# Attention scores of four heads as one TensorE step over both partition halves and two PSUM banks

## The chip, the cores and the metric

The program runs on one core of one Trainium2 chip. The metric is the device time of one execution in microseconds (us), taken as the median of several runs. The five engines of the core run their own instruction streams and meet at semaphores: TensorE (PE in the rows; its weight loads are PEld), VectorE (DVE), ScalarE (ACT), GpSimd (POOL) and SyncE (SP), which issues the DMAs here.

## The reference

The model is a stack of four residual blocks on x of 16 batches x 512 tokens x 128 channels. The change touches the first block, attention with 16 heads of width 64; the block `b` is an attention across heads, and the two `ffn` blocks are mixtures of 16 experts (for query, key, value and output) around a causal attention over the 512 tokens.

```python
x = x + attn_a(layernorm(x))
x = x + ffn(layernorm(x))
x = x + attn_b(layernorm(x))
x = x + ffn(layernorm(x))

def attn_a(X):                                                 # T = 512 tokens
    Q, K, V, R = X @ Wq + bq, X @ Wk, X @ Wv, X @ Wr + br      # 16 heads, dq = 64
    valid = (d >= 0) & (d < 128)                               # d = t - p: a window of 128 keys
    extra = einsum('bhtn,ntp->bhtp', R, where(valid, b_nd[:, d], 0))
    logits = einsum('bhtd,bhpd->bhtp', Q, K) / sqrt(64) + where(valid, 0, -1e9) + extra
    return (softmax(logits) @ V) @ Wproj + bproj
```

Because the window is 128 keys, a tile of 128 query tokens sees its own tile of keys and the one before it.

## The kernel before, in words

**Stages.** A pass of the kernel's loop works on several batches at once, each in another stage: `Q` and `A` (first attention) on batch i, `R` (routing of the first ffn) on i-1, `F1` (first ffn) on i-2, `B` (second attention) and `F2` (second ffn) on i-3. Three passes fill this pipeline, a hardware loop runs 13 full passes (i = 3 to 15), and four shorter passes drain it.

**Units of the first attention.** The scores are made per unit: unit u is query tile t = u // 8 and a pair of heads p = u % 8. `heads(u)` (line 33) gives the two heads; both are even for an even u and both odd for an odd u. Head `h` lies in partitions 64 * (h % 2) to 64 * (h % 2) + 63 of QT and KT, so the two matmuls of an even unit read partitions 0 to 63 and those of an odd unit partitions 64 to 127. In the trace they are the `64*128` matmuls of line 1322. Tile 0 has 128 keys per head, tiles 1 to 3 have 256. An f32 matmul is two MATMUL instructions in the trace, so one unit is four.

**Steps of one unit.** `("A", "s", u)`: TensorE writes both heads' scores into bank S0 (u even) or S1 (u odd) (line 1322); VectorE adds the bias tile E, writes the logits to L[:, u % LOGITS] and takes the row maximum (line 1120), and negates it (line 1126); ScalarE takes the exponential in place (line 875). `("A", "t", u)`: TensorE transposes the probabilities into bank TP (line 1330), ScalarE copies them to PT (line 811). `("A", "o", u)`: TensorE multiplies them by V into bank OV (line 1341). After four units VectorE divides by the sums into AO (line 1132) and `pt` transposes that (line 1351, bank S0 or S1); after eight `pp` projects (lines 1356 and 1358). `g` makes the relative bias of a tile (line 1300, again in S0 or S1), which SP sends through memory into E. LOGITS = 3 is the number of units whose logits are kept.

**What sets the order.** There is no dynamic order. `in_order` (from line 311) is a list planner: it takes the steps of all stages, each with estimated times per engine from `parts`, dependencies from `needs`, and bank rules from `takes`, `banks_of` and `frees`, adds preferences from a table, and writes one fixed sequence for each engine. TensorE therefore does everything in the written order and waits in front of a step that is not ready. Any change of a cost or a dependency may move steps anywhere in the pass.

**Other names in the rows.** Line 1260 is the expert matmuls (`bank_X<-FPT,wf`), the QKV projections (`a_xT,wqkv`) and the projection R of stage Q (`a_xT,wr`); line 1376 broadcasts an expert's routing weight; lines 1401, 1409 and 1415 are the attention inside F1 and F2; line 1364 and line 1370 are the routing's logits and transposed weights; line 999 normalizes (a_xn for stage Q, QT for stage B); lines 655 and 792 are stage B's products on GpSimd; line 1288 transposes a_xn.

## Time and profile before

| | us |
|---|---|
| median of 3 runs | 4788.49 (4788.12 to 4805.43) |
| span of the profiled execution | 4788.0 |
| TensorE matmul busy | 4176.3 (87%) |
| VectorE busy | 2793.2 (58%) |
| ScalarE busy | 2305.4 (48%) |
| GpSimd busy | 1753.6 (37%) |
| passes of the loop, from copy to copy of res_r | 280.0 to 286.3 |
| matmuls of line 1322, busy | 535.5 (2048 instructions) |

The first row of the trace starts at 0 and the last ends at 4788.0, so the profiled execution's span and the median of the runs are half a microsecond apart, and no time lies around the span. Shares of busy time are averages over the whole program. The loop's passes look alike, so one of them (1424.2 to 1704.3 us) is read closely below; times in the rows are counted from the start of the span.

### The profile page before, as it was taken

Reading aid. Unit: us, or ns where it says so; the run is one execution under the profiler, and the core shown is the slowest. Engines: PE = TensorE matmul, PEld = TensorE weight load, DVE = VectorE, ACT = ScalarE, POOL = GpSimd, SP = SyncE. Lnnn points to the kernel's source line nnn. Section 1 sums busy time; section 2 is a strip of 40 time slices with the busy share of each in tenths; the row PEclk is TensorE's granted clock in tenths of the full one; section 3 lists DMA queues with packets and bytes.
Section 4 is the critical chain, followed back from the end, with each engine's and each line's share of the span. In section 5 each row is a group of like instructions: output and inputs, shape, how many; then the busy total and the mean of one; then the engine's idle time right before and its main releaser. Section 6 shows DMA issues by size and latency. Waiting matters only on the chain.

```text
span 4788.0 us, 70489 instructions
## 1 busy us (share of the span) xinstructions
PE 4176.3 (87%) x20450; PEld 2490.9 (52%) x20450; DVE 2793.2 (58%) x7551; ACT 2305.4 (48%) x5485; POOL 1753.6 (37%) x1444
## 2 busy tenths in 40 slices
PE   3889989799898989989898998989899898987677
PEld 1755646456464645646364564636456463553333
DVE  2233575656657575665757566575656757564665
ACT  3455545364564536455453545645454553633233
POOL 1001252524415252341625235162523416253663
PEclk9779989899898989989898998989899898987778
DMA  5231112011120201112020211202011120100000
GB/s 165 73 99 54 64 40 69 16 58 41 40 72 31 74 15 63 42 40 72 27 69 17 67 45 40 69 29 67 19 61 51 40 69 30 57 26 1 3 0 5
DMA packets 183846, 229.93 MB, mean 48 GB/s; under 512 B 14739, under 2 KB 163598, under 8 KB 166030
## 3 DMA queue, kind: packets, MB, share of 16 engines
q1 hardware_dynamic: 174990, 220.77, 14.0%
q10 hardware_dynamic: 8448, 4.20, 0.3%
q8 instruction: 198, 3.24, 0.3%
q14 instruction: 210, 1.72, 0.1%
HBM read 145.25 MB, written 79.69 MB: 47 GB/s over the span
## 4 chain that ended last, share of the span: by engine, by line
PE 63%; DVE 15%; issue 8%; POOL 6%; ACT 6%; SPq 1%; DMA 0%; POOLq 0%; DVEq 0%; ACTq 0%
PE bank_X L1260 19%; PE bank_S L1322 9%; PE bank_OV L1341 8%; PE bank_TP L1330 4%; PE bank_X L1376 4%; PE bank_TP L1358 3%; PE bank_S L1260 3%; POOL FPT L778 2%; DVE a_xn L999 2%; DVE KT L992 2%; DVE RT L1109 2%; DVE xs L1165 2%; ACT L L875 2%; ACT FPT L811 1%; PE bank_S L1351 1%
## 5 line engine op out<-in xcount | busy, mean ns | idle before, releaser
L778 POOL TENSOR_TENSOR FPT<-xs,FPT 128x512 f16<-128x512 f32 x768 | 929.0, 1214 | 2074.3 <-ACT FPT L811 2073.2
L1260 PE MATMUL bank_X<-FPT,wf 128*128 128x512 f16 x6144 | 1571.3, 394 | 60.3 <-POOL FPT L778 48.2
L811 ACT ACTIVATE FPT<-xs 128x512 f16<-128x512 f32 x1024 | 633.6, 628 | 1042.8 <-DVE xs L1165 1038.9
L1260 PEld LDWEIGHTS bank_X<-FPT,wf 128*128 128x128 f16 x6144 | 605.8, 102 | 830.6 <-issue 130.3
L1165 DVE TENSOR_TENSOR xs<-bank_X,f_xT 128x512 f32<-128x512 f32 x512 | 353.0, 689 | 522.7 <-PE bank_X L1376 506.3
L1120 DVE CUSTOM_DVE_ANT_0 L<-bank_S,E 128x256 f32<-128x256 f32 (+1 forms) x1024 | 359.5, 388 | 467.2 <-PE bank_S L1322 439.2
L875 ACT ACTIVATE L<-L,nmx 128x256 f32<-128x256 f32 (+1 forms) x1024 | 483.1, 476 | 237.1 <-DVE nmx L1126 236.3
L1322 PE MATMUL bank_S<-KT,QT 64*128 64x256 f32 (+1 forms) x2048 | 535.5, 400 | 25.5 <-DVE mx L1120 13.2
L1341 PEld LDWEIGHTS bank_OV<-V,PT 128*128 128x128 f32 x3584 | 490.2, 206 | 53.7 <-issue 19.8
L1341 PE MATMUL bank_OV<-V,PT 128*128 128x64 f32 x3584 | 505.1, 286 | 3.5 <-ACT PT L811 3.5
L1376 PE MATMUL bank_X<-rwT,select 128*128 128x512 bf16 x1024 | 410.6, 405 | 53.4 <-DVE xs L1165 47.3
L1322 PEld LDWEIGHTS bank_S<-KT,QT 64*128 64x128 f32 x2048 | 332.4, 203 | 155.0 <-issue 95.6
L792 POOL TENSOR_TENSOR QT<-KT,V 128x1024 f32<-128x1024 f32 x128 | 367.2, 2891 | 93.1 <-DVE KT L992 93.1
L1165 DVE TENSOR_TENSOR xs<-bank_X,aoT 128x512 f32<-128x512 f32 x512 | 336.9, 684 | 79.3 <-PE bank_X L1376 59.5
L811 ACT ACTIVATE PT<-bank_TP 128x512 f32<-128x512 f32 (+1 forms) x512 | 275.3, 538 | 204.2 <-PE bank_TP L1330 202.2
L1330 PE MATMUL bank_TP<-ident,L 128*128 128x128 f32 x1792 | 313.2, 294 | 26.6 <-ACT L L875 15.3
L1330 PEld LDWEIGHTS bank_TP<-ident,L 128*128 128x128 f32 x1792 | 218.3, 153 | 84.4 <-issue 49.8
L1171 DVE TENSOR_TENSOR FPT<-xs,FPT 128x512 f16<-128x512 f32 x256 | 204.1, 797 | 55.3 <-ACT FPT L811 50.7
L1376 PEld LDWEIGHTS bank_X<-rwT,select 128*128 128x128 bf16 x1024 | 107.5, 105 | 227.9 <-DVE xs L1165 117.8
L811 ACT ACTIVATE G<-bank_S 128x512 f32<-128x512 f32 x256 | 148.4, 591 | 101.7 <-PE bank_S L1300 96.4
L875 ACT ACTIVATION_READ_ACCUMULATOR L<-L,nmx 128x1 f32 x1024 | 196.7, 192 | 0.0
L655 POOL TENSOR_TENSOR V<-QT 128x1024 f32<-128x1024 f32 x64 | 181.4, 2834 | 4.5 <-POOL QT L762 4.1
(193 smaller groups left out, 5218.4 us busy)
## 6 DMA issues: line engine op xcount, KB each, us to landing
E<-bias_scratch SPq DMA_DIRECT2D x128, 1024.0 KB, 4.8
bias_scratch<-G SPq DMA_DIRECT2D x128, 512.0 KB, 4.5
bias_scratch<-E SPq DMA_DIRECT2D x8, 1024.0 KB, 10.7
res_a<-in_L_attn_a_X SPq DMA_DIRECT2D x16, 256.0 KB, 2.9
out<-res_y ACTq DMA_DIRECT2D x16, 256.0 KB, 5.2
V<-in_L_attn_a_Wq SPq DMA_DIRECT2D x1, 512.0 KB
V<-in_L_attn_a_Wk SPq DMA_DIRECT2D x1, 512.0 KB
V<-in_L_attn_a_Wv SPq DMA_DIRECT2D x1, 512.0 KB
```

The costliest lines, as they stand in the source:

```text
L778: v.tensor_tensor(out=xparts[:, e % 4, 1], in0=xs[:, e % 4], in1=xparts[:, e % 4, 0], op=ALU.subtract).then_inc(lo_pool[g].sem, 1)
L792: v.tensor_tensor(out=W2[:, half * 1024:half * 1024 + 1024].rearrange("p (h d g) -> p h d g", d=DB, g=HB), in0=pb[:, t, half * 128:half * ...
L811: return v.activation(dst, src, ACT.Copy, scale=scale)
L875: i = v.activation(L[:, u % LOGITS, h, lo:], L[:, u % LOGITS, h, lo:], ACT.Exp, bias=nmx[:, u % LOGITS, h:h + 1], accum_out=sums[:, t % 2, ...
L1120: i = v.tensor_tensor_reduce(out=L[:, u % LOGITS, h, lo:], in0=bank[n][:, h * 2 * P + lo:(h + 1) * 2 * P], in1=E[:, p // 4, head % 8, lo:] ...
L1165: v.tensor_tensor(out=xs[:, e % 4], in0=filled_bank(bank_of(s))[:, :], in1=(f_xT if phase == "qkv" else aoT)[:, :], op=ALU.mult).then_inc( ...
L1171: v.tensor_tensor(out=xparts[:, e % 4, 1], in0=xs[:, e % 4], in1=xparts[:, e % 4, 0], op=ALU.subtract).then_inc(lo_dve[g].sem, 1)
L1260: last = mm(to, w(i), xv(j), start=start and n == 0, stop=stop and n == 2)
L1322: i = mm(to[:, h * 2 * P + lo:(h + 1) * 2 * P], QT[part, head // 2, cols(t)], KT[part, head // 2, max(t - 1, 0) * P:(t + 1) * P], start=Tr ...
L1330: i = trp(to[:, cols(n)], L[:, u % LOGITS, h, cols(c)], ident[:, :])
L1341: i = mm(bank["OV"][:, head % 8 * DQ:(head % 8 + 1) * DQ], PT[:, u % 2, h * len(keys) + n, :], V[:, kt, head * DQ:(head + 1) * DQ], start= ...
L1376: mm(clear(bank_of(s))[:, :], select[:, s[3], :], rwT[:, :], start=True, stop=True).then_inc(full[g][bank_of(s)].sem, 1)
```

## The change

Two units, 2k and 2k + 1, become one TensorE step `("A", "ss", k)`: four matmuls that alternate between the partition halves and between the banks S0 and S1 (head 0 of the even unit, head 0 of the odd unit, head 1 of the even unit, head 1 of the odd unit). VectorE's and ScalarE's parts stay per unit (`("A", "s", u)` without a TensorE part). The new step needs both banks, and the transposes of the units up to 2k + 1 - LOGITS; LOGITS grows from 3 to 4 (L, mx and nmx get a fourth place). In the planner a pair costs TensorE 1.1 (0.6 in tile 0) where two units cost 2 x 0.85. Line numbers after the edit are higher by 6 up to line 1315 and by 9 behind the new step.

```diff
--- before.py
+++ after.py
@@ -37,7 +37,7 @@
     return [p // 2 * 4 + p % 2 + 2 * h for h in range(2)]
 
 
-LOGITS = 3
+LOGITS = 4
 
 
 
@@ -50,8 +50,8 @@
     s = list(PROLOGUE)
     for u in range(U + 2):
         t, p = divmod(u, HP)
-        if u < U:
-            s.append(("A", "s", u))
+        if u < U and u % 2 == 0:
+            s += [("A", "ss", u // 2), ("A", "s", u), ("A", "s", u + 1)]
         if 1 <= u <= U:
             s.append(("A", "t", u - 1))
         if u >= 2:
@@ -173,7 +173,9 @@
     if k == "g":
         return [("pe", .22), ("act", .5)]
     if k == "s":
-        return [("pe", .85), ("dve", .95), ("act", .65)]
+        return [("dve", .95), ("act", .65)]
+    if k == "ss":
+        return [("pe", 1.1 if s[2] >= HP // 2 else .6)]
     if k == "o":
         return [("pe", .43)] + [("dve", .8)] * (s[2] % 4 == 3)
     if k == "pp":
@@ -225,10 +227,12 @@
     elif k == "g":
         half = s[2] * 4 + s[3]
         return [(("Q", "r", s[3]), 0)] + [(g_step(*divmod(half - 1, 4)), 4.5)] * (s[3] % 2 == 0 and half > 0)
+    elif k == "ss":
+        last = 2 * s[2] + 1 - LOGITS
+        return [(("A", "v", 3, 1), 0)] + [(("A", "t", last), 0)] * (last >= 0)
     elif k == "s":
         t, p = divmod(s[2], HP)
-        n = [(("A", "v", 3, 1), 0), (g_step(t, p // 4 * 2 + 1), 10)]
-        n += [(("A", "t", s[2] - LOGITS), 0)] * (s[2] >= LOGITS)
+        n = [(("A", "ss", s[2] // 2), 0), (g_step(t, p // 4 * 2 + 1), 10)]
         return n + ([(("A", "s", (t - 1) * HP + p // 4 * 4 + 3), 4.5)] if t else [])
     elif k == "t":
         n = [("A", "s", s[2])] + [("A", "o", s[2] - 2)] * (s[2] >= 2)
@@ -274,13 +278,15 @@
 
 def frees(s):
 
-    return 1 if s[1] in ("s", "bc", "sc", "gl", "bp") else len(parts(s)) - 1
+    return 0 if s[1] == "s" else 1 if s[1] in ("bc", "sc", "gl", "bp") else len(parts(s)) - 1
 
 
 def takes(s):
 
     if s[1] == "mm" and s[3] == 0:
         return ["X0", "X1", "X2"] if s[2] == "qkv" else ["X1"]
+    if s[1] == "ss":
+        return ["S0", "S1"]
     if s[1] == "o" and s[2] % 4 == 0:
         return ["OV"]
     return [] if s[1] in ("o", "qkve", "oe") else banks_of(s)
@@ -291,7 +297,7 @@
     stage, k = s[:2]
     engine = parts(s)[n][0]
     if engine == "pe":
-        return engine, stage in "QAB", "b" if k in ("bo", "br") else k if k in ("s", "o", "t", "pp", "pt", "bc", "mm", "sc", "tp") else ""
+        return engine, stage in "QAB", "b" if k in ("bo", "br") else k if k in ("ss", "o", "t", "pp", "pt", "bc", "mm", "sc", "tp") else ""
     if engine == "dve" and stage not in "AB":
         return engine, stage in "QAB", "lo" if k == "bc" and n == 3 else ""
     return engine, stage in "QAB", "" if engine == "pool" and k not in ("bv", "bq") else k
@@ -1309,19 +1315,22 @@
                         t, h = s[2:]
                         three(clear(bank_of(s))[:, :], lambda i: a_xT[:, i, cols(t)],
                               lambda i: wqkv[:, 2, i, h * TOK:(h + 1) * TOK]).then_inc(full[g][bank_of(s)].sem, 1)
-                    elif k == "s":
-                        u = s[2]
-                        t = u // HP
-                        if u == 0:
+                    elif k == "ss":
+                        pair = [2 * s[2], 2 * s[2] + 1]
+                        t = pair[0] // HP
+                        if s[2] == 0:
                             ready("A", "v", NT - 1, 1)
-                        n = bank_of(s)
-                        to = clear(n)
+                        to = [clear(bank_of(("A", "s", u)), ("A", "s", u)) for u in pair]
                         lo = 0 if t else P
-                        for h, head in enumerate(heads(u)):
-                            part = slice(head % 2 * DQ, head % 2 * DQ + DQ)
-                            i = mm(to[:, h * 2 * P + lo:(h + 1) * 2 * P], QT[part, head // 2, cols(t)],
-                                   KT[part, head // 2, max(t - 1, 0) * P:(t + 1) * P], start=True, stop=True)
-                        i.then_inc(full[g][n].sem, 1)
+                        for h in range(2):
+                            for u, into in zip(pair, to):
+                                head = heads(u)[h]
+                                part = slice(head % 2 * DQ, head % 2 * DQ + DQ)
+                                i = mm(into[:, h * 2 * P + lo:(h + 1) * 2 * P], QT[part, head // 2, cols(t)],
+                                       KT[part, head // 2, max(t - 1, 0) * P:(t + 1) * P], start=True, stop=True)
+                                if h == 1:
+                                    done = full[g][bank_of(("A", "s", u))]
+                                    i.then_inc(done.sem, 1)
                     elif k == "t":
                         u = s[2]
                         pe.wait_ge(probs.sem, probs.at(b, u))
```

What the planner makes of it, in the loop. **TensorE, third tile of queries to fourth, around the routing of stage R** (`KT,QT` are scores, `ident,L` transposed probabilities, `V,PT` the product with V). Before:

```order
L1322 MATMUL bank_S1<-KT,QT 128x256 x2
L1341 MATMUL bank_OV<-V,PT 128x64 x4
L1322 MATMUL bank_S0<-KT,QT 128x256 x2
L1280 REGISTER_ALU
L1330 MATMUL bank_TP<-ident,L 128x128 x4
L1341 MATMUL bank_OV<-V,PT 128x64 x4
L1280 REGISTER_ALU
L1322 MATMUL bank_S1<-KT,QT 128x256 x2
```

After:

```order
L1350 MATMUL bank_OV<-V,PT 128x64 x4
L1286 REGISTER_ALU
L1339 MATMUL bank_TP<-ident,L 128x128 x4
L1286 REGISTER_ALU
L1329 MATMUL bank_S0<-KT,QT 128x256
L1329 MATMUL bank_S1<-KT,QT 128x256
L1329 MATMUL bank_S0<-KT,QT 128x256
L1329 MATMUL bank_S1<-KT,QT 128x256
L1350 MATMUL bank_OV<-V,PT 128x64 x4
```

Where a single unit's scores stood ahead of each transposition or two, all of two units stand together, alternating between S0 and S1, once for every two transpositions.

**TensorE, where stage Q enters the pass** (`ident,a_xn` transposes the normalized input, `a_xT,wr` projects it, `FPT,wf` into X0, X1, X2 are the last experts of F1). Before:

```order
L1260 MATMUL bank_X0<-FPT,wf 128x512 x3
L1260 MATMUL bank_X1<-FPT,wf 128x512 x3
L1284 REGISTER_ALU
L1278 REGISTER_ALU
L1288 MATMUL bank_S1<-ident,a_xn 128x128 x4
L1260 MATMUL bank_X2<-FPT,wf 128x512 x3
L1270 ISA
L1260 MATMUL bank_S0<-a_xT,wr 128x512 x3
L1260 MATMUL bank_S1<-a_xT,wr 128x512 x3
```

After:

```order
L1294 MATMUL bank_S1<-ident,a_xn 128x128 x4
L1266 MATMUL bank_X1<-FPT,wf 128x512 x3
L1266 MATMUL bank_X2<-FPT,wf 128x512 x3
L1391 REGISTER_ALU
L1266 MATMUL bank_X0<-FPT,wf 128x512 x3
L1276 ISA
L1266 MATMUL bank_S0<-a_xT,wr 128x512 x3
L1266 MATMUL bank_S1<-a_xT,wr 128x512 x3
L1266 MATMUL bank_X1<-FPT,wf 128x512 x3
L1266 MATMUL bank_X2<-FPT,wf 128x512 x3
```

The transposition of a_xn stood ahead of the last part of the last expert; now it stands ahead of the last five parts (14's second and third and all three of expert 15), two of which also stand behind the first two projections.

**VectorE at the same place** (`KT<-V` is a reduction of stage B, `a_xn<-res_a` the normalization of stage Q, `a_xT<-bank_S1` the low part of its transposition). Before:

```order
L991 TENSOR_TENSOR KT<-KT,QT 128x256
L992 TENSOR_REDUCE KT<-V 128x128
L594 REGISTER_ALU
L992 TENSOR_REDUCE QT<-KT 128x16
L1219 RECIPROCAL QT<-QT 128x16
L999 TENSOR_SCALAR a_xn<-res_a,ln_a 128x128 x4
L992 TENSOR_REDUCE KT<-V 128x128
L946 SCALAR_TENSOR_TENSOR a_xT<-bank_S1,a_xT 128x512
```

After:

```order
L997 TENSOR_TENSOR KT<-KT,QT 128x256
L1005 TENSOR_SCALAR a_xn<-res_a,ln_a 128x128 x4
L998 TENSOR_REDUCE KT<-V 128x128
L600 REGISTER_ALU
L998 TENSOR_REDUCE QT<-KT 128x16
L1225 RECIPROCAL QT<-QT 128x16
L952 SCALAR_TENSOR_TENSOR a_xT<-bank_S1,a_xT 128x512
```

The normalization moved ahead of a reduction of stage B and of two small operations. On GpSimd its square root moved with it, ahead of the low part of expert 14.

## Rows read from the trace of the kernel before

**Rows 1.** The page, part 1: busy time of each engine.
```profile
PE 4176.3 (87%) x20450; PEld 2490.9 (52%) x20450; DVE 2793.2 (58%) x7551; ACT 2305.4 (48%) x5485; POOL 1753.6 (37%) x1444
```
**Rows 2.** Stretches of one pass: busy time by engine, TensorE's granted clock, DMA.
```profile
core 0: us, PE busy (x) PEld busy (x) DVE busy (x) ACT busy (x) POOL busy (x), PEclk, DMA share, GB/s
...
1600.00:1650.00 50.00, 49.28 (x287) 33.60 (x285) 33.34 (x106) 37.67 (x107) 8.90 (x8) 1.00 0.29 96
1650.00:1704.00 54.00, 51.89 (x340) 42.40 (x338) 31.75 (x136) 29.44 (x83) 7.50 (x9) 0.97 0.20 65
sum 280.00, PE 254.15 PEld 152.24 DVE 174.31 ACT 142.62 POOL 108.62; mean PE 25.41 PEld 15.22 DVE 17.43 ACT 14.26 POOL 10.86
```
**Rows 3.** TensorE's longest waits in that pass: us, times, longest.
```profile
PE bank_S L1288 <- DVE a_xn L999: 6.4, 1, 6.4
PE bank_X L1409 <- ACT xs L811: 4.5, 3, 1.7
```
**Rows 4.** The same stretches' view for line 1322 alone, whole pass.
```profile
1424.20:1704.30 280.10, 32.87 (x128) 20.39 (x128) 0.91 0.15 48
```
**Rows 5.** Timeline of TensorE: start, us, line, tiles, count; clock at full rate.
```profile
1645.20 1.00 PE L1341 MATMUL bank_OV<-V,PT 128*128 128x64 f32 x8
1646.05 0.81 PE L1260 MATMUL bank_X<-FPT,wf 128*128 128x512 f16 x3
...
1656.86 1.13 PE L1322 MATMUL bank_S<-KT,QT 64*128 64x256 f32 x4
1657.92 1.10 PE L1341 MATMUL bank_OV<-V,PT 128*128 128x64 f32 x8
1658.95 1.13 PE L1322 MATMUL bank_S<-KT,QT 64*128 64x256 f32 x4
```
**Rows 6.** Timeline, third pass: two units' scores that happen to be neighbours, full clock.
```profile
504.77 1.14 PE L1322 MATMUL bank_S<-KT,QT 64*128 64x256 f32 x8
505.84 1.10 PE L1341 MATMUL bank_OV<-V,PT 128*128 128x64 f32 x8
```
**Rows 7.** Timeline, first pass, half clock: two neighbours, then one unit alone.
```profile
126.24 2.27 PE L1322 MATMUL bank_S<-KT,QT 64*128 64x256 f32 x8
...
132.45 2.07 PE L1322 MATMUL bank_S<-KT,QT 64*128 64x256 f32 x4
```
**Rows 8.** Timeline of the pass where the first tile's scores begin.
```profile
1547.35 0.72 PE L1322 MATMUL bank_S<-KT,QT 64*128 64x128 f32 x8 [0.76 <-ACT V L811]
1548.95 0.71 PE L1322 MATMUL bank_S<-KT,QT 64*128 64x128 f32 x4 [0.88 <-DVE mx L1120]
1550.14 0.43 PE L1330 MATMUL bank_TP<-ident,L 128*128 128x128 f32 x2 [0.48 <-ACT L L875]
```
**Rows 9.** Timeline near the pass's end: one unit's scores, maximum and exponential.
```profile
1687.85 1.13 PE L1322 MATMUL bank_S<-KT,QT 64*128 64x256 f32 x4
...
1689.16 0.42 DVE L1120 CUSTOM_DVE_ANT_0 L<-bank_S,E 128x256 f32<-128x256 f32 x1 [0.28 <-PE bank_S L1322]
...
1689.97 0.17 DVE L1126 TENSOR_SCALAR nmx<-mx 128x2 f32<-128x2 f32 x1
...
1694.05 0.51 ACT L875 ACTIVATE L<-L,nmx 128x256 f32<-128x256 f32 x1
```
**Rows 10.** Timeline: normalizations on VectorE, and GpSimd beside the second.
```profile
1430.41 1.11 DVE L999 TENSOR_SCALAR QT<-res_y,QT 128x128 f32<-128x128 f32 x4
...
1473.60 8.46 DVE L999 TENSOR_SCALAR a_xn<-res_a,ln_a 128x128 f32<-128x128 f32 x4
...
1476.50 5.48 POOL L792 TENSOR_TENSOR QT<-KT,V 128x1024 f32<-128x1024 f32 x2
```
**Rows 11.** Stretches as in rows 2: the first pass, and the routing near the end.
```profile
118.00:150.00 32.00, 30.86 (x116) 24.77 (x115) 8.02 (x42) 14.10 (x45) 0.00 (x0) 0.50 0.35 122
...
1670.20:1688.90 18.70, 18.70 (x127) 15.62 (x126) 14.11 (x67) 10.42 (x33) 0.00 (x0) 1.00 0.21 75
```
**Rows 12.** The page, part 6: a DMA's line, count, size and us to landing.
```profile
E<-bias_scratch SPq DMA_DIRECT2D x128, 1024.0 KB, 4.8
```

## The prediction

> **What bounds the kernel now.** I read the page's busy times first: TensorE is busy 87% of the span, no other engine over 58% [rows 1]. An average hides stages, so the second view is one pass of the loop in stretches [rows 2]: of 280.0 us TensorE is busy 254.15, and from 1600 to 1704, where nearly all the wide scores lie, it is busy 101 of 104 us, while VectorE has 65 and ScalarE 67. There the pass goes as fast as TensorE's written sequence. The third view, TensorE's waits, says where its other 26 us go: the two longest entries are stage Q's normalized input and the exponentials of F1's attention [rows 3], both ahead of this region. The fourth is what the change edits: line 1322 is busy 32.87 us of a pass, 128 instructions for 32 units [rows 4].
>
> **What one unit costs.** In the timeline at full clock a wide unit (tiles 1 to 3) starts at 1656.86 and the next step at 1657.92: 1.06 us. The eight matmuls of line 1341 take 0.85 us to the next start among full-height work (1645.20 to 1646.05) and 1.03 between two units (1657.92 to 1658.95), so going into and out of a score step costs 0.18 more [rows 5]. A unit costs 1.24 us of TensorE.
>
> **What a pair costs.** The trace holds the answer already, since the old order sometimes puts two units side by side. In the third pass eight instructions start at 504.77 and the next step at 505.84: 1.07 us, the price of one unit [rows 6]. At half clock two units take 2.27 us and one 2.07 [rows 7]. In tile 0 eight take 0.72 and four 0.71 [rows 8]. The two units lie in different partition halves and different banks, and TensorE runs them at the same time, even in the old order, where a unit's two matmuls follow one another. So I price the alternating pair as such a neighbour pair, 1.07 + 0.18 us.
>
> The Trainium skill speaks against a full doubling: TensorE: Matmul & The Clock Gate, Part 3, "Measured speedup vs the span model", has four row tiles at 3.07 times one, not 4. An estimate from that page would be 1.54 times for two tiles, which adds some 0.26 us to a pair and 3 us to a pass. The trace does not agree: its pair streams as fast as one unit, and the measurement decides.
>
> **The sum for a pass of the loop.** (1) Tiles 1 to 3 hold 24 units. In the loop's old order they stand apart, in 24 steps; in the new one they are 12. Each pair saves 2 x 1.24 - 1.25 = 1.23 us, twelve of them 14.8 us, all where TensorE is busy.
> (2) Tile 0: units 0 and 1, and 6 and 7, were neighbours already. Units 2 to 5 become two steps. Unit 2 used to run inside the wait for the first exponential, between 1548.95 and 1550.14 [rows 8], so taking it away there gains nothing, and of three exposed steps of about 1.1 us (half of the 2.27 and 2.07 of rows 7, for half the keys) two are left: 1.0 us.
> (3) New waits. A pair delivers two units at once to engines that take them one by one. From a unit's start to VectorE's first maximum is 1.31 us, to the negated maximum's end 2.29 [rows 9]; ScalarE's two exponentials are 0.51 each plus the sums, about 1.1, so a first unit can be transposed 3.4 us after the pair's start and the second about 1 us later. The new order puts 2.6 to 4.3 us of other TensorE steps between a pair's end and its first transposition in the last tile, just enough. Two places are tight: the pair needs both banks, so behind a `pt` it waits for ScalarE's copy (about 0.5 us for one pair of the last tile); and the routing of stage R has its 27 small VectorE operations between lines 1364 and 1370, where VectorE is busy 14.11 of 18.70 us [rows 11] and the new sequence leaves it about 15.6. I take 2 us; bounds 0 and 6 (a wait of 0.5 us ahead of each of the twelve pairs).
> (4) Moved steps around stage Q. TensorE now waits for a_xn with five expert parts still to do, where it had one. Before, a_xn took 8.46 us for four operations, against 1.11 for the same four elsewhere, and it ended with GpSimd's products (1476.50 plus 5.48) [rows 10]: each operation seems to wait for a GpSimd one. Three operations earlier it meets two short GpSimd operations first, which ends it about 2.8 us sooner; but the five parts of three matmuls, about 0.65 us at full and 1.3 at half clock, come behind it, F1's query and key arrive some 3 us later, and the projections of stage Q are interleaved with F1's attention, where their VectorE part meets GpSimd too. Bounds: 2.8 us gained, 6.5 lost (five parts at half clock). I take 2.5 lost, since F1's attention is the chain that the waits name behind it [rows 3].
> Sum: 14.8 + 1.0 - 2.0 - 2.5 = 11.3 us of 280, and 13 passes give 147 us.
>
> **The first three passes.** They hold three batches' scores too. There TensorE ran at half clock for long stretches (118 to 150: granted 0.50, busy 30.86 of 32) [rows 11], where a pair would save over 2 us, but several pairs were neighbours already, and denser scores may let the clock stay low longer. I take 7 us each, 21 in all; bounds 0 and 45. The four draining passes have no scores: 0.
>
> L's fourth place and the planner's other moves issue nothing new. VectorE's and ScalarE's instructions are the same in number and size, and the DMAs too; the bias for a half tile comes through two transfers one behind the other, the second 4.8 us to landing [rows 12] and the first much like it, and about 12 us of TensorE's steps still lie between the last `g` and the pair that needs it, so it stays hidden; without that cover it would cost 2 us a pass.
>
> 4788.0 - 147 - 21 = 4620 us.
>
> **The rivals.**
> - *Full gain.* Waits (3) near nothing and (4) a small gain: 15.8 + 1 = 17 us a pass, 221 + 21: about 4545. For it: the planner leaves 2.6 us or more before each transposition. Against: (4).
> - *The softmax chain takes the place of TensorE.* Everything at its bad bound: 15.8 - 6 - 6.5 = 3.3 a pass, 43 us and nothing from the first passes: about 4745. Against: in the last 54 us VectorE has 31.75 and ScalarE 29.44 [rows 2], so both keep slack even in 46.
> - *The change does not do what it says.* If alternating between halves and banks costs what it hides (a pair at twice a unit), nothing is saved and (3) and (4) stay: 4788 + 13 x 4.5, at worst about 4845; if only part of it is lost, about no change. Against: rows 6 and 7, though their order is not the new one.
> - *Slower: the clock.* The first pass shows TensorE at half clock through 32 us of scores, transpositions and products while 96% busy [rows 11]; the same kind of work runs at 0.97 in the last 54 us of a loop pass [rows 2]. The pair shortens the streaming in this stretch, and a new wait early in it could let the granted clock fall to 1.2 GHz and stay there to the pass's end. About 38 us would become 70: 32 lost against 11.3 gained, 21 a pass, about 4788 + 270 = 5060. It decides from 11 us lost, a third of the stretch at half clock. The Trainium skill says that too little activity puts the clock back to half (TensorE: Matmul & The Clock Gate, Part 1); rows 2 and 11 show both levels for this work.
>
> **How the numbers follow.** Forecast 4620, its own range 4560 to 4710: 0.68. Full gain (below 4560): 0.10. Softmax chain (4710 to 4764): 0.10. About no change, from the third rival's milder half: 0.05. Slower, from its bad half or the clock: 0.07. A difference of 0.5%, 24 us, is about what a measurement of this kernel can tell from no change; faster by more is the sum of the first three, 0.88. The range, 4545 to 4745, reaches from the full gain to the bad bounds and leaves out the last 12 in 100 and the ends of the two beside the forecast.
>
> **What the new profile should show.** The score matmuls (line 1329 in the new numbering) in rows of x8, 1.07 us to the next start at full clock, busy about 18 us a pass instead of 32.87. Passes of about 269 us instead of 280 to 286. TensorE busy near 254 - 15 = 239 a pass, VectorE and ScalarE unchanged in sum. Its wait for a_xn shorter, its waits for line 1109 and for F1's exponentials longer. The granted clock still near 1 in the last 50 us of a pass. The prediction is wrong if a pair takes more than about 1.3 us, if TensorE's waits for ScalarE (lines 875 and 811) grow by over 5 us a pass, or if the clock falls there.

## The result, and the profile after

| | before | changed |
|---|---|---|
| median, us | 4782.5 (20 runs) | 4804.7 (20 runs) |
| span of the profiled execution, us | 4788.0 | 4812.7 |
| ratio, 95% interval | 1 | 1.0047 (1.0034 to 1.0059) |
| TensorE busy, us | 4176.3 | 4006.7 |
| score matmuls busy, us | 535.5 | 307.9 |

The forecast of 4620 us was wrong, and the time lies above its range of 4545 to 4745. What the change is about did happen: the score matmuls are busy 228 us less, and TensorE as a whole 170 us less, since its other steps are busy 58 us longer. The kernel is 0.5% slower all the same.

The page of the changed kernel, parts 1 and 5 (busy us, mean ns | idle before and what ended it); compare [rows 1]:
```profile
PE 4006.7 (83%) x20450; PEld 2394.6 (50%) x20450; DVE 2802.3 (58%) x7551; ACT 2314.7 (48%) x5485; POOL 1743.0 (36%) x1444
...
L1339 PE MATMUL bank_TP<-ident,L 128*128 128x128 f32 x1792 | 322.6, 302 | 74.5 <-ACT L L881 50.5
...
L1329 PE MATMUL bank_S<-KT,QT 64*128 64x256 f32 (+1 forms) x2048 | 307.9, 427 | 21.4 <-ACT V L817 13.2
...
L1306 PE MATMUL bank_S<-bfun,RT 128*128 128x512 f16 x256 | 109.0, 436 | 81.7 <-DVE RT L1115 81.2
```
The instructions are as many as before, but TensorE waits longer: in the whole trace it waited 15.3 us for exponentials ahead of transpositions before and 50.5 now, and 5.2 us for RT (stage Q's projection, whose low part is VectorE's) ahead of `g` and 81.2 now.

**One pass against [rows 2 to 4].** Line 1329 alone over a pass, and TensorE's longest waits in it (us, times, longest):
```profile
1414.95:1697.00 282.05, 18.39 (x128) 11.70 (x128) 0.90 0.14 48
```
```profile
PE bank_S L1306 <- DVE RT L1115: 6.0, 2, 5.4
PE bank_S L1294 <- DVE a_xn L1005: 5.5, 1, 5.5
PE bank_X L1266 <- POOL FPT L784: 5.0, 4, 1.8
PE bank_S L1266 <- DVE RT L1115: 4.2, 2, 2.6
PE bank_X L1385 <- DVE xs L1171: 3.9, 7, 1.2
PE bank_S L1360 <- DVE AO L1138: 3.3, 3, 1.3
```
The scores take 18.39 us of the pass where they took 32.87, as forecast (18). The pass takes 282.05, not 269; it is one of the shorter ones, and the mean over the 13 passes is 285.2 where it was 281.8.

**Front and back.** From here on I cut each of the 13 loop passes in two: the *front* runs from the copy of res_r to the first scores (stage Q, projections, the end of F1), the *back* from there to the next copy. One pass in these two stretches, before and changed (us, busy us of each engine, then TensorE's granted clock):
```profile
1424.24:1547.35 123.11, 101.94 (x416) 47.85 (x417) 89.12 (x163) 53.84 (x99) 73.75 (x56) 0.87 0.09 29
1547.35:1704.27 156.92, 152.21 (x862) 104.38 (x862) 85.22 (x310) 88.77 (x243) 34.86 (x32) 0.95 0.19 63
```
```profile
1414.95:1543.04 128.09, 100.64 (x417) 49.03 (x417) 93.47 (x161) 54.59 (x99) 72.76 (x56) 0.87 0.08 28
1543.04:1697.00 153.96, 140.94 (x863) 96.78 (x864) 82.55 (x311) 89.20 (x243) 35.13 (x32) 0.93 0.19 64
```
And the sum of all 13 backs, before and changed (stretches, then busy us):
```profile
sum 2039.88, PE 1979.62 PEld 1357.24 DVE 1107.65 ACT 1154.67 POOL 453.32; mean PE 152.28 PEld 104.40 DVE 85.20 ACT 88.82 POOL 34.87
```
```profile
sum 2036.94, PE 1864.19 PEld 1289.18 DVE 1082.76 ACT 1158.65 POOL 454.34; mean PE 143.40 PEld 99.17 DVE 83.29 ACT 89.13 POOL 34.95
```
A back took 156.9 us and takes 156.7; TensorE stood still in it for (2039.88 - 1979.62) / 13 = 4.6 us and now for 13.3. The clock's records give the third number, the part of a back at half clock: 17.1 us before, 28.0 now. What is left when idle time and half of the half-clock time are taken off a back I call its *work*, an estimate of TensorE's steps at full rate: 156.9 - 4.6 - 8.6 = 143.7 before, 156.7 - 13.3 - 14.0 = 129.4 now. (The part of the idle time that lies at half clock is taken off one and a half times; that blurs the work by a microsecond or two. A comparison further down gives 0.4 us in place of 0.5 for each microsecond at half clock; with that the work falls by 13.3 instead of 14.3, and the clock costs 4.4 instead of 5.4.)

So the ledger of a pass, which adds up by the way it is made, is: work 14.3 less, idle time 8.7 more, clock 5.4 more, front 3.6 more (124.9 to 128.5). The sum is +3.4 us, and 13 of them are 44. The third copy of res_r, which ends the three passes that fill the pipeline, comes at 556.3 instead of 576.7, so these gained 20.4; the four draining passes lost 0.9. That is 44.2 - 20.4 + 0.9 = 24.7, the whole difference of the spans.

### The profile page after: what moved, and what is told of

The parts are those of the page before. It is cut to its first block, busy times and chain, and to the rows that moved or that the text cites. A ratio compares the mean times of both kernels' runs of the same rounds, so it can differ in the third digit from the quotient of the medians.

```text
span 4812.7 us, 70519 instructions
## 1 busy us (share of the span) xinstructions
PE 4006.7 (83%) x20450; PEld 2394.6 (50%) x20450; DVE 2802.3 (58%) x7551; ACT 2314.7 (48%) x5485; POOL 1743.0 (36%) x1444
## 4 chain that ended last, share of the span: by engine, by line
PE 59%; DVE 16%; issue 9%; ACT 6%; POOL 6%; DMA 2%; SPq 1%; POOLq 0%; DVEq 0%; ACTq 0%
PE bank_X L1266 20%; PE bank_OV L1350 6%; PE bank_S L1329 5%; PE bank_X L1385 4%; PE bank_TP L1339 4%; PE bank_TP L1367 3%; PE bank_S L1266 3%; POOL FPT L784 2%; DVE KT L998 2%; ACT L L881 2%; PE bank_X L1424 2%; DVE L L1126 2%; DVE xs L1171 2%; DVE a_xn L1005 2%; PE bank_S L1360 1%
## 5 line engine op out<-in xcount | busy, mean ns | idle before, releaser
L784 POOL TENSOR_TENSOR FPT<-xs,FPT 128x512 f16<-128x512 f32 x768 | 909.1, 1187 | 2001.8 <-ACT FPT L817 2000.8
L1350 PEld LDWEIGHTS bank_OV<-V,PT 128*128 128x128 f32 x3584 | 511.0, 214 | 47.7 <-issue 24.4
L1350 PE MATMUL bank_OV<-V,PT 128*128 128x64 f32 x3584 | 523.7, 294 | 2.4 <-DVE AO L1138 2.0
L1339 PE MATMUL bank_TP<-ident,L 128*128 128x128 f32 x1792 | 322.6, 302 | 74.5 <-ACT L L881 50.5
L1329 PE MATMUL bank_S<-KT,QT 64*128 64x256 f32 (+1 forms) x2048 | 307.9, 427 | 21.4 <-ACT V L817 13.2
L1339 PEld LDWEIGHTS bank_TP<-ident,L 128*128 128x128 f32 x1792 | 233.9, 160 | 125.3 <-issue 57.5
L1329 PEld LDWEIGHTS bank_S<-KT,QT 64*128 64x128 f32 x2048 | 194.3, 218 | 107.7 <-issue 75.5
L1306 PE MATMUL bank_S<-bfun,RT 128*128 128x512 f16 x256 | 109.0, 436 | 81.7 <-DVE RT L1115 81.2
## 6 DMA issues: line engine op xcount, KB each, us to landing
bias_scratch<-E SPq DMA_DIRECT2D x8, 1024.0 KB, 10.7
```

The costliest lines, as they stand in the source:

```text
L784: v.tensor_tensor(out=xparts[:, e % 4, 1], in0=xs[:, e % 4], in1=xparts[:, e % 4, 0], op=ALU.subtract).then_inc(lo_pool[g].sem, 1)
L1329: i = mm(into[:, h * 2 * P + lo:(h + 1) * 2 * P], QT[part, head // 2, cols(t)], KT[part, head // 2, max(t - 1, 0) * P:(t + 1) * P], start= ...
L1339: i = trp(to[:, cols(n)], L[:, u % LOGITS, h, cols(c)], ident[:, :])
L1350: i = mm(bank["OV"][:, head % 8 * DQ:(head % 8 + 1) * DQ], PT[:, u % 2, h * len(keys) + n, :], V[:, kt, head * DQ:(head + 1) * DQ], start= ...
```

## The experiments

All figures of this table but time and ratio are means over the 13 passes of the profiled run. The ratio is to the kernel before, run on the same chip beside it. That kernel's own median lies between 4777 and 4793 us from one set of rounds to another, so two rows of different sets compare by their ratios; differences of medians blur by some 10 us.

| kernel | us | ratio (95%) | front | back | idle | half clock | work |
|---|---|---|---|---|---|---|---|
| before | 4782 | 1 | 124.9 | 156.9 | 4.6 | 17.1 | 143.7 |
| changed | 4805 | 1.005 | 128.5 | 156.7 | 13.3 | 28.0 | 129.4 |
| front_old_back_new | 4757 | 0.994 (.991-.996) | 127.1 | 153.9 | 13.7 | 22.6 | 128.9 |
| front_new_back_old | 4851 | 1.013 (1.010-1.016) | 129.4 | 157.4 | 5.8 | 18.2 | 142.6 |
| unit_by_unit | 4802 | 1.003 (1.001-1.006) | 128.4 | 154.9 | 14.1 | 24.4 | 128.6 |
| same_half | 5049 | 1.055 (1.052-1.058) | 129.1 | 170.3 | 11.1 | 40.2 | 139.1 |
| kept_order | 4863 | 1.019 (1.016-1.022) | 124.2 | 162.7 | 20.4 | 26.5 | 129.0 |
| kept_order_second | 5237 | 1.097 (1.094-1.100) | 124.2 | 187.4 | 33.5 | 53.4 | 127.2 |
| ring_four_alone | 4817 | 1.009 (1.006-1.011) | 125.3 | 158.8 | 7.1 | 18.6 | 142.4 |
| old_price | 4745 | 0.994 (.992-.996) | 122.1 | 158.8 | 16.1 | 30.4 | 127.5 |
| kept_order_own_bank | 4930 | 1.029 (1.026-1.032) | 125.2 | 166.1 | 19.3 | 32.4 | 130.6 |
| changed_own_bank | 4746 | 0.991 (.988-.993) | 125.7 | 152.0 | 10.7 | 24.0 | 129.3 |
| old_price_own_bank | 4822 | 1.007 (1.005-1.009) | 126.4 | 156.9 | 15.8 | 25.1 | 128.6 |
| old_price_ring_five | 4702 | 0.981 (.978-.983) | 122.3 | 155.2 | 13.6 | 26.7 | 128.2 |
| short_softmax_changed | 4697 | 0.984 (.981-.986) | 128.9 | 149.3 | 10.3 | 20.2 | 128.9 |
| short_softmax_old | 4733 | 0.990 (.987-.993) | 125.5 | 154.8 | 3.9 | 14.7 | 143.6 |
| changed_ring_five | 4719 | 0.987 (.985-.990) | 127.9 | 149.8 | 13.2 | 15.4 | 128.9 |
| own_bank_ring_five | 4688 | 0.979 (.976-.981) | 127.2 | 147.4 | 9.8 | 14.6 | 130.4 |
| longer_ways_changed | 4623 | 0.966 (.964-.968) | 123.8 | 149.3 | 12.0 | 14.9 | 129.9 |
| longer_ways_ring_five | 4723 | 0.987 (.985-.990) | 125.9 | 151.5 | 12.3 | 20.8 | 128.8 |

### Which half of the pass lost it

The planner is asked for both orders in each full pass, and the sequences of TensorE, VectorE and ScalarE are spliced at their first step of scores. GpSimd keeps the front's order through the whole pass. The main lines of front_old_back_new (the other kernel has True and False exchanged):

```diff
+    first, then = plan(stages, False), plan(stages, True)
...
+    for e in ("pe", "dve", "act"):
+        i, j = starts_at(first[e]), starts_at(then[e])
...
+        out[e] = first[e][:i] + then[e][j:]
+    out["pool"] = first["pool"]
```

> In the full passes every engine follows the old order up to its first step of scores and the new order (with pairs) from there on; the ring is four, the first three passes have the new order. Theory 1 (the two halves of a pass add up: the new front costs 5 us a pass more than the old, the new back 3 us less): 13 x 3 = 39 and the first passes' 20 less than the old kernel's 4782, about 4723. Rival 2 (the score region is held by something that pairs do not shorten, so that whatever the front gives back is waited for in the back): no more than the first passes' 20 us, 4762 or later. Rival 3 (the forecast's own sum, 14 us a pass saved in the back once the front is the old one): about 4590.

> The reverse: new order up to the first step of scores, then the old order with single units; the first three passes have the old order. Theory 1 (the halves add up): 13 x 5 us lost in front and nothing gained, 4782 + 65, about 4847. Rival 2 (a late front is caught up in the back): within 15 us of 4782.

The new front ahead of the old back cost 1.3%, 60 us of 4793 (the kernel before in those rounds), as theory 1 said (65). The old front ahead of the new back gained 0.6%, 30 us, where theory 1 wanted 59 and rival 2 at most 20; some 27 of them are the first passes (third copy at 549.3 instead of 576.7). Rival 3, the forecast's own sum, fell: with the old front the back still idles 13.7 us. Its front takes 127.1 us, though its order is the old one; that it begins behind another back may be why, which no run shows. So the halves don't quite add up, and the front is the smaller part of the miss.

### Is the pair's saving real

```diff
-                        for h in range(2):
-                            for u, into in zip(pair, to):
+                        for u, into in zip(pair, to):
+                            for h in range(2):
```

> The changed kernel, but the pair's four matmuls run head 0 and head 1 of the even unit, then those of the odd unit, without alternation. Theory (two neighbouring row halves run together whatever the order, as the old kernel's neighbours at 504.77 did): line 1329 busy near 308 us and the time within 5 us of 4805. Rival (without alternation only the middle two matmuls overlap): a pair of tiles 1 to 3 takes 1.6 us instead of 1.07, busy near 420, and up to 12 x 0.5 us a pass, 80 us, later.

```diff
-                                part = slice(head % 2 * DQ, head % 2 * DQ + DQ)
+                                part = slice(0, DQ)
```

> The changed kernel, but both units of a pair read partitions 0 to 63, so that the odd unit's scores are those of the even heads and the two units cannot run together; a pair streams twice as long, all else and the written order stay. Rival 1 (TensorE's streaming still sets the pace of the new order): 12 x 1.06 and 4 x 0.7 us a pass longer, 15.5 x 16 = about 250 us, 5050. Theory (in the new order a large part of the pair's saving falls into waits for VectorE and ScalarE): well under half of that, 4830 to 4920.

Part 5 of the page, first unit_by_unit, then same_half:
```profile
L1329 PE MATMUL bank_S<-KT,QT 64*128 64x256 f32 (+1 forms) x2048 | 299.7, 416 | 21.6 <-ACT V L817 13.2
```
```profile
L1329 PE MATMUL bank_S<-KT,QT 64*128 64x256 f32 (+1 forms) x2048 | 538.9, 413 | 19.9 <-ACT V L817 13.2
```
Without the alternation the scores are busy 299.7 us and the time is the same within the intervals (ratios 1.003 and 1.005): neighbours in two halves run together whatever the order. In one half they are busy 538.9, as the old kernel's 535.5 were, so the overlap is what saves. Taking it away cost 244 us, and my theory that waits would soak up well over half fell; the rival's 5050 was met. But not term by term: of the 13.6 us by which a back is longer, 9.7 are work and 6.1 are clock (40.2 us at half instead of 28.0), while 2.2 less are idle. So longer steps of TensorE are not hidden in its waits, and the exact 5050 is in part luck.

The new order without the overlap is a kernel of 5049 us, where the old one, with scores as busy, takes 4793 in the same rounds: that is what joining and reordering cost where the overlap doesn't pay for them. And it idles 11.1 us in a back, though its TensorE has as many microseconds of scores as the old kernel's: most of the new idle time isn't there because TensorE became faster.

### The old order with pairs

The planner orders single units; every step keeps its place by planned time, as far as the needs of the pairs allow, and the pair asks for the place of its first unit (or, in the second kernel, its second):

```diff
+    def place(p):
+        s, n = p
+        if s[:2] == ("A", "ss"):
+            return old[("A", "s", 2 * s[2] + SECOND), 0] - SECOND * 0.01
+        return old[s, n + (s[:2] == ("A", "s"))]
```

> Pairs and a ring of four, but in the old kernel's order: the planner orders single units as before, and each pair then stands where its first unit stood, or just behind what it needs. Beside the scores 4 steps of TensorE's and 4 of ScalarE's stand elsewhere than in the old kernel, none of VectorE's or GpSimd's, where the changed kernel moved 76, 73 and 53. Theory (the pair saves what its rows say, and the new sequence of the other steps gives it back): TensorE idle in the back of a pass stays near the old 5 us instead of 13, the pass takes 269 to 273 us, and the kernel 4610 to 4680. Rival (scores that come two at a time make waits and half clock in any order, since VectorE and ScalarE take them one by one): idle in the back grows to 10 us or more here too, and the kernel takes over 4740.

> The same, but a pair stands where its second unit stood, so that its first unit's scores come later than in the old order. Theory: the old order left some slack behind a unit's scores, and the kernel is within 30 us of the one with the pair at its first unit's place. Rival (the distance from scores to transposition is what decides): the transpositions wait, 1 us for each of 12 pairs, 150 us later than the other.

Both theories fell, and the first run's rival (idle time of 10 us or more in any order, over 4740 us) was borne out. With hardly anything else moved the kernel is 1.9% slower, and with the pair at its second unit's place 9.7%: the back idles 20.4 and 33.5 us. The second kernel takes 374 us more than the first, far beyond its rival's 150. TensorE's timeline in a back of kept_order:
```profile
1608.19 0.38 PE L1367 MATMUL bank_S<-bfun,RT 128*128 128x512 f16 x1
1608.77 0.65 PE L1413 MATMUL bank_TP<-ident,L 128*128 128x128 f32 x4 [0.21 <-ACT L L942]
1610.93 2.08 PE L1403 MATMUL bank_S<-KT,QT 64*128 64x256 f32 x8 [1.51 <-ACT G L878]
1612.94 0.90 PE L1492 MATMUL bank_X<-ident,xs 128*128 128x128 f32 x3
1613.64 0.91 PE L1424 MATMUL bank_OV<-V,PT 128*128 128x64 f32 x4
1615.57 0.66 PE L1434 MATMUL bank_S<-ident,AO 128*128 128x128 f32 x4 [1.02 <-DVE AO L1199]
```
The pair waits 1.51 us for ScalarE's copy of `g` out of one of its two banks. A single unit needs one bank alone, and in the old kernel's whole trace no step of scores waits for that copy. The same in this kernel's list of waits (us, times, longest), with those for VectorE to have read a score bank, ahead of pt and ahead of pairs:
```profile
PE bank_S L1403 <- ACT G L878: 66.2, 64, 1.5
...
PE bank_S L1434 <- DVE mx L1187: 42.0, 42, 1.8
...
PE bank_S L1403 <- DVE mx L1187: 32.3, 27, 1.6
```

### The ring alone, and the planner's price

```diff
-LOGITS = 3
+LOGITS = 4
```

> The old kernel with LOGITS = 4 and single units; the planner, given the freedom, moves 66 steps of TensorE's, 21 of VectorE's and 35 of ScalarE's. Theory (each new sequence of this planner costs something, since its preferences were set for the old one): 0 to 60 us slower than 4782. Rival (the ring gives the softmax slack): faster by 10 to 40.

```diff
-        return [("pe", 1.1 if s[2] >= HP // 2 else .6)]
+        return [("pe", 1.7)]
```

> The changed kernel with one number of the planner changed: a pair costs it 1.7 on TensorE, as two units did, instead of 1.1 (0.6 in tile 0). Theory (the low price lets the planner set what follows a pair closer than VectorE and ScalarE can answer): idle in the back falls from 13 to about 8 us, and the kernel takes 20 to 60 us less than the changed one's 4805. Rival (the price decides little; it is the pair's two banks and its needs that reshuffle the rest): within 20 us of 4805.

The ring of four with single units costs 0.9%, as its theory said (0 to 60 us), by the order that the planner makes of it. The price took 59 us off by the medians and 51 by the ratios, as the theory said, but not for its reason: the back idles more (16.1, not 8), and the gain is in front (122.1 instead of 128.5) and in the first passes (third copy at 541.9 instead of 556.3).

### A bank of their own for g and pt

```diff
+        if PAIRS and k in ("g", "pt"):
+            return ["TP"]
```

(PAIRS is True in these kernels.)

> The kernel with pairs in the old order, but g and pt write bank TP, which t and pp already share, and no longer the score banks S0 and S1; TP's uses then follow one another in a fixed order, for which 18 of TensorE's and 17 of ScalarE's steps move. Theory (a pair takes both score banks away at once, so each g and pt behind it waits for VectorE to read them, and each pair behind a g or pt for the copy: 140 us of waits in the trace of the kept order): idle in the back falls from 20 us to under 12, and the kernel takes 4863 less 13 x 8 or more, under 4760. Rival (the waits come from the softmax chain's length and only change their name): within 30 us of 4863.

> The changed kernel with g and pt in bank TP; the planner orders anew. Theory of the banks: its idle in the back holds 3.35 us a pass ahead of pt; with that gone and shorter half clock behind it, 4 to 8 us a pass, 4805 less 50 to 100. Rival (a new sequence of the planner moves the time by its own tens of us whatever the banks do): anywhere within 60 us of 4805, with waits of other names.

> The kernel with the old price for a pair (4745 us), with g and pt in bank TP. Theory of the banks: 2.2 us a pass ahead of pt and what clock they cost, 4690 to 4715. Rival (TP, where eight transpositions of a tile wait for ScalarE's copies, becomes the place of the wait): 4745 or later.

The theory of the banks was not borne out as the general cause. In the kept order the waits for the score banks shrink, and waits for TP take their place (idle 19.3, the kernel 1% slower still, outside the theory's range and the rival's). The changed kernel gains 1.4% (58 us by the medians, 68 by the ratios, in the theory's range of 50 to 100 and at the edge of the rival's 60), with 2.6 us less idle, though its first three passes take 38 us longer. The old price's kernel loses 1.3%. Of three orders one gained. The bank wait of the timeline above is real, but it is one of several that stand behind one another.

### A ring of five

```diff
-LOGITS = 4
+LOGITS = 5
```

> The kernel with the old price, with LOGITS = 5: a pair need only wait for the transposition five units back. Theory (the ring of four does not hold the pair; banks and the softmax chain do): within 20 us of 4745. Rival (the ring does, through the 7.4 us a pass that TensorE waits for exponentials): 30 us or more faster.

> The changed kernel with LOGITS = 5 and nothing else. Theory R (a ring of four ties each pair to a transposition only three units back, so pairs are sent late or what they wait for is late): as much off as the fifth place took off the kernel with the old price (44 us), 4750 to 4775. Rival (that gain was the luck of one sequence): between 4780 and 4850.

> The changed kernel with g and pt in bank TP (4746 us) and LOGITS = 5. Theory R: 30 to 50 us less than 4746, and with that the fastest of all. Rival: within 25 us of 4746.

The fifth place took 0.012 to 0.018 off the ratio in all three, more than the intervals (44, 85 and 58 us); theory R stands, and twice gained more than it said, while my theory ahead of the first of them (within 20 us) fell. In the changed kernel the back's idle time is the same (13.2 against 13.3), and what is less is the time at half clock, 15.4 us against 28.0, and with it the back by 6.9 us. So the ring of four was a hindrance, but not by the sum of TensorE's waits. This kernel has 8.6 us more idle time in a back than the kernel before and less half clock (15.4 against 17.1).

### A shorter softmax

```diff
+                        lo = P + 64
                         for h, head in enumerate(heads(u)):
                             i = v.activation(L[:, u % LOGITS, h, lo:], L[:, u % LOGITS, h, lo:], ACT.Exp,
```

(and the same ahead of VectorE's operation of line 1126; L is filled with zeros once.)

> The changed kernel, with VectorE's and ScalarE's operations of a unit (bias and maximum, exponential) on the last 64 keys of each head alone instead of 256 or 128; the rest of the probabilities is left out. TensorE's work, the copies and every order stay. It takes some 0.5 us off each of the two engines' parts of a wide unit, 1 us off the way from scores to transposition. Theory A (what a pair brings is work for VectorE and ScalarE in lumps of two, and TensorE's waits and its half clock in the back come from there): idle in the back falls from 13 to under 7 us, half clock from 28 to under 20, the kernel at 4690 or less. Theory B (the softmax is not what is late; the new sequence as a whole is): less than 40 us off 4805.

> The same cut in the old kernel. Both theories: TensorE hardly waits for the softmax there (1.1 us a pass ahead of the transpositions, 1.0 ahead of pt, 0.9 ahead of the scores), so 0 to 40 us off 4782. If it gains as much as the changed kernel does, the softmax weighs on both and theory A has no ground.

The changed kernel gains 2.1% by it (0.984 against 1.005), the old one 1.0%. The back's idle time falls by 3.0 us in the one and 0.7 in the other, its half clock by 7.8 and 2.4. So the softmax weighs more on the pairs, as theory A has it, but for 3 of 8.7 us of idle time. None of theory A's three figures was reached: 10.3 us of idle time are left and not under 7, half clock is 20.2 and not under 20, the time 4697 and not 4690. Theory B (less than 40 us off) fell. The old kernel's 49 us are a little over the 40 expected, and 38 us of it lie in its first three passes (the third copy comes at 538.8 instead of 576.7).

### Longer ways in the planner

```diff
     elif k == "t":
-        n = [("A", "s", s[2])] + [("A", "o", s[2] - 2)] * (s[2] >= 2)
+        return [(("A", "s", s[2]), .8)] + [(("A", "o", s[2] - 2), 0)] * (s[2] >= 2)
...
     elif k == "pt":
-        n = [("A", "o", s[2] * HP + 4 * s[3] + 3)]
+        return [(("A", "o", s[2] * HP + 4 * s[3] + 3), .8)]
```

> The changed kernel (ring of four) with two delays given to its planner: a unit's transposition is due 0.8 us later behind its exponentials, and pt 0.8 us later behind the last products, so that it puts other steps of TensorE's between; nothing else is edited. Theory (the waits ahead of transposition and pt, 3.4 and 3.35 us a pass, are there because the planner holds these ways for shorter than they are): idle in the back falls from 13 to under 10 us, and the kernel takes 4740 to 4780. Rival (the softmax cannot be had earlier relative to TensorE, the waits stay or move to other steps): within 25 us of 4805 or slower.

> The same two delays in the fastest kernel so far (g and pt in bank TP, LOGITS = 5, 4688 us). Theory: with five places the later transpositions cost nothing, idle in the back falls from 9.8 to under 8 us, 4640 to 4675. Rival: within 15 us of 4688 or slower.

Two numbers turn the changed kernel into one of 4622.7 us, 3.4% faster than before. The sum of its 13 backs, of its 13 fronts, and its waits in one pass:
```profile
sum 1940.76, PE 1785.15 PEld 1226.24 DVE 1063.43 ACT 1152.58 POOL 460.12; mean PE 137.32 PEld 94.33 DVE 81.80 ACT 88.66 POOL 35.39
```
```profile
sum 1609.96, PE 1349.68 PEld 634.80 DVE 1153.62 ACT 705.47 POOL 958.43; mean PE 103.82 PEld 48.83 DVE 88.74 ACT 54.27 POOL 73.73
```
```profile
PE bank_X L1266 <- POOL FPT L784: 4.2, 3, 3.7
PE bank_S L1266 <- DVE RT L1115: 3.0, 2, 2.5
PE bank_X L1418 <- ACT xs L817: 2.9, 3, 1.1
PE bank_TP L1339 <- ACT PT L817: 2.3, 4, 0.7
```
The waits that were aimed at are shorter: ahead of transpositions and pt TensorE idles 3.1 us in a back instead of 6.8. But others came (`g` waits 1.8 us, 1.5 of them for a score bank, and pp 1.3 us more), and the back's idle time is 12.0 us, not under 10. The gain is elsewhere: half clock 14.9 instead of 28.0 in the back, a front of 123.8 us instead of 128.5, in which `g` waits far less for RT (15.4 us in the whole trace instead of 81.2) and TensorE less for a_xn (43.7 instead of 81.0), and first passes 34.5 us shorter. A back is 7.4 us shorter and a front 4.7; 13 x 12.1 + 34.5 = 192 us, the difference of the spans. So neither the theory (4740 to 4780) nor the rival came true: the theory named the place, not the size or the way. In the second kernel the same delays cost 35 us, as its rival had it (slower), with 2.5 us more idle and 6.2 more half clock: the delays are no cure either, and each is one order out of many.

### The clock, seen inside one kernel

Two backs of front_old_back_new, three stretches and their sum each:
```profile
1237.80:1290.00 52.20, 48.36 (x255) 25.89 (x258) 22.47 (x87) 25.59 (x74) 18.46 (x16) 0.97 0.13 43
1290.00:1340.00 50.00, 45.99 (x307) 32.77 (x310) 31.56 (x100) 37.47 (x98) 9.49 (x8) 1.00 0.27 94
1340.00:1386.47 46.47, 40.29 (x296) 34.64 (x296) 27.81 (x123) 25.81 (x74) 7.13 (x8) 0.94 0.18 64
sum 148.67, PE 134.64 PEld 93.30 DVE 81.84 ACT 88.87 POOL 35.08; mean PE 44.88 PEld 31.10 DVE 27.28 ACT 29.62 POOL 11.69
```
```profile
1797.00:1850.00 53.00, 49.99 (x253) 27.42 (x256) 21.68 (x81) 24.64 (x69) 18.51 (x16) 0.90 0.12 41
1850.00:1900.00 50.00, 45.57 (x289) 32.09 (x294) 32.02 (x98) 37.82 (x102) 9.27 (x8) 0.97 0.25 87
1900.00:1954.30 54.30, 48.18 (x316) 40.95 (x317) 29.24 (x131) 26.75 (x75) 7.14 (x8) 0.84 0.19 63
sum 157.30, PE 143.73 PEld 100.46 DVE 82.94 ACT 89.21 POOL 34.92; mean PE 47.91 PEld 33.49 DVE 27.65 ACT 29.74 POOL 11.64
```
The instructions are the same, and so is the idle time (14.0 and 13.6 us). The granted clock is not: 9.4 us at 1.2 GHz in the first, 30.7 in the second, and the second is 8.6 us longer. That is the clock's price by itself, 0.4 us for each microsecond at half (the table's *work* takes 0.5).

Here is one fall of the clock, in the changed kernel's timeline and stretches near the routing of stage R:
```profile
1650.31 0.60 PE L1339 MATMUL bank_TP<-ident,L 128*128 128x128 f32 x4
...
1654.98 0.39 PE L1306 MATMUL bank_S<-bfun,RT 128*128 128x512 f16 x1
1655.71 1.07 PE L1373 MATMUL bank_X<-simn,f_xT 128*128 128x16 f32 x8 [0.34 <-ACT f_xT L817]
1657.82 1.11 PE L1360 MATMUL bank_S<-ident,AO 128*128 128x128 f32 x4 [1.04 <-DVE AO L1138]
1658.73 1.06 PE L1339 MATMUL bank_TP<-ident,L 128*128 128x128 f32 x4
```
```profile
1646.00:1652.00 6.00, 6.00 (x52) 5.44 (x49) 4.04 (x20) 3.34 (x11) 0.23 (x1) 1.00 0.47 141
1652.00:1657.00 5.00, 4.44 (x32) 3.20 (x30) 3.77 (x23) 2.54 (x7) 1.69 (x3) 1.00 0.45 159
1657.00:1664.00 7.00, 6.18 (x28) 5.21 (x28) 4.39 (x18) 2.89 (x8) 0.62 (x1) 0.51 0.37 102
```
Two short waits stand on either side of the routing's small matmuls. The granted clock goes to 1.2 GHz at 1657.19, within the second, and four transpositions then take 1.06 us instead of 0.60. In [rows 2] the old kernel had 1.00 from 1600 to 1650 and 0.97 from there to the pass's end. These are the last 50 us of the changed kernel's pass:
```profile
1647.00:1697.00 50.00, 44.59 (x307) 37.66 (x308) 28.95 (x130) 26.23 (x74) 7.13 (x8) 0.87 0.18 60
```
Over the 13 passes the granted clock of the last 50 us is 0.83 to 0.91, where it was 0.95 to 0.97.

## Why the prediction was wrong

**Term (1) and (2), the pair's saving: right.** 15.8 us a pass were forecast; the work of a back fell by 14.3 (13.3 with the measured price of the clock). The estimate of 0.26 us more for a pair that the prediction sets aside comes out as 0.31 (2 x 1.06 / 1.54 - 1.07); it entered no sum. The pair's price of 1.07 us stands (1645.45 to 1646.51 in the changed kernel's timeline is 1.06), and so does its reason, which unit_by_unit and same_half show from both sides. The third rival, that the pair doesn't do what it says, is out. That TensorE's time is the kernel's time was right as well: in same_half 231 us more of scores cost 244, though part of that came by the clock.

**Term (3), new waits: this is the step that failed.** I took 2 us a pass, with a bound of 6. The idle time in the back grew by 8.7, and 5.4 us of half clock came beside it, for which the sum had no term. Idle time went up to 9.8 us or more in every one of the 16 kernels with pairs, and is 7.1 or less in each of the four with single units, the ring of four among them. So it comes with joining units to pairs, not with one unlucky order or the ring, and same_half shows that it hardly needs their overlap. What it is made of is shown in part: 3 us hang on the softmax's length, and in the kept order the longest waits are for the two score banks, which `g` and pt want too, though another bank for these only moved them. In the changed kernel the back's idle time stands ahead of transpositions (3.4 us, 1.1 before), pt (3.4, 1.0 before), and the experts' broadcasts and matmuls (2.2 and 2.0, before 0.3 and 0.0). That last part, 4 us, was not taken apart by any run; that the new order calls for those steps sooner than their inputs are ready is how I read it. My bound priced a wait ahead of each pair alone, and there TensorE idles 1.1 us in a back, less than the 1.6 before. The bound should have priced every step whose distance to what it needs the new order shortens.

**The clock was no term at all,** only a rival, and one that needed a collapse (a third of a 38 us stretch). It went the mild way: 11 us more at half clock in a back, in short pieces, one of them within a wait of a microsecond. The trace to see it in was there: at 1.2 GHz for 17 of a back's 157 us even in the old kernel. Here 5.4 us of clock came with 8.7 us of waits, but the one doesn't follow from the other's sum: changed_ring_five idles as long with less half clock than the old kernel, and the two backs above idle alike with 9.4 and 30.7 us of it. What decides it is open. The Trainium skill (TensorE: Matmul & The Clock Gate, Part 1) has the clock fall with low activity. The fall at 1657.19, within a wait, agrees; the difference between the two backs these rows do not explain.

**Term (4), stage Q: sign right, size 3.6 instead of 2.5, by another way.** The transposition of a_xn came 2.9 us earlier in the pass, as forecast (2.8). But behind it `g` waits for RT, VectorE's low part of the projections, 5.4 us in the pass shown, and over a front TensorE idles 26.0 us instead of 21.6. I had priced the five moved expert parts, and named the VectorE operations behind the projections without a price. Why these come late was not tried. front_new_back_old shows this front at work by itself: 60 us.

**The first three passes and the draining ones: right,** 20.4 us gained against 21, and 0.9 lost against 0. So close a hit is luck in part: with pairs the third copy came anywhere from 521.8 to 631.5 us, by the order. The wait for the bias tile, which I called hidden, costs TensorE nothing that the trace shows. VectorE waits 38.6 us for the tile in eight waits, seven of them of 5.4 us at the same place of seven passes; in the other six passes the same 5.4 us are put down to scores.

**The softmax rival** (4745, with waits at 6 and stage Q at 6.5 us) stood nearest to the size of the waits, but it is not shown as the mechanism. Its sign, TensorE's waits for ScalarE growing by over 5 us a pass, did not come: over the 13 passes they went from 8.1 to 8.9 us a pass. The waits for VectorE went from 14.8 to 24.7 and those for GpSimd from 2.4 to 5.1, with both engines' busy time all but unchanged. The other sign, the clock in the last 50 us, did come: 0.83 to 0.91.

**And yet 4620 was there to be had.** longer_ways_changed runs in 4623. That this is the forecast's number is chance: its first three passes gain 54.9 us where I had 21, and each of the 13 loop passes 8.7 us where I had 11.3. It is the same program in another order, with 240 us between it and kept_order and over 600 to kept_order_second, all with 127 to 131 us of work. The forecast read the saving from the rows and all but took the order for granted; the order was the larger number.

## What to carry to other kernels

When a static planner makes the sequence, an edit to its costs or needs buys a new order of everything, and the new order can cost as much as the edit saves: run a few orders (another price, a delay on the ways whose waits the trace names, one more buffer) before judging the edit. Joining two steps into one saves the engine's time but takes both of their buffers at once and hands its followers work in lumps, so price each follower's distance, not the joint step alone. And where the granted clock is part of the time, add up its half-clock microseconds beside the waits, since they can move when the waits' sum doesn't.

## What the hardware showed beside that

Matmuls on partitions 0 to 63 and 64 to 127 run at the same time without being interleaved in the program: 299.7 us busy unit by unit, 307.9 alternating, 538.9 when both read the same half. And one program, with the same instructions and the same idle time, has passes of 273.2 and of 286.6 us in one execution (front_old_back_new), so that a single pass is no measure of a change of a few microseconds; the mean of thirteen is.
